# Count matrix of a graph kernel: the strips unrolled on three engines, and table entries read 14 at a time

### What does this kernel compute?

```python
def _segment_sum(src, seg, n):
    return jax.ops.segment_sum(src, seg, n)
...
s = jax.ops.segment_sum(x[src], dst, num_segments=N_NODES)   # layer 0, twice
deg = jax.ops.segment_sum(jnp.ones(...), dst, num_segments=N_NODES)
...
msg_in = jnp.concatenate([h[dst], h[src], e], axis=1)        # layer 2: e = edge_attr_128
act_e = msg_in @ Wm.T + bm
a = jax.ops.segment_sum(act_e, dst, num_segments=n_nodes) / denom
...
h = _aggregate(feature, src, dst, n)                         # layer 3, twice
```

### What was edited?

The loop of 49 rounds of two strips becomes, on SyncE, a loop of 7 rounds of 14 strips. On VectorE, PE and ScalarE there is no loop over strips any more: 98 copies of the strip's code follow each other, with the strip's number a constant, and 14 table entries are read ahead of every 14 copies. The inner loop over the visits of a strip stays. The other stage that uses `windows` is called with the old count of two.

```diff
--- before.py
+++ after.py
@@ -24,6 +24,7 @@
 D = 128
 WIN = 32
 NWIN = -(-N // WIN)
+ATONCE = 14
 NPAD = NWIN * WIN
 KB = -(-N // P)
 ROWS = KB * P
@@ -300,17 +301,28 @@
         return bounded(self.nc, self.eng.snap(self.reg), self.most)
 
 
-def windows(m, eng, wins, body):
+def windows(m, eng, wins, body, count=2):
 
 
     nc = m.nc
     lo, end = Held(m, eng, "lo", NG - 1), Held(m, eng, "end", NG)
-    with eng.Fori(0, NWIN, 2) as w0:
-        entries = window_entries(nc, eng, wins, bounded(nc, eng.snap(w0), NWIN - 2), 2)
-        for u, entry in enumerate(entries):
+    with eng.Fori(0, NWIN, count) as w0:
+        entries = window_entries(nc, eng, wins, bounded(nc, eng.snap(w0), NWIN - count), count)
+        for j, entry in enumerate(entries):
             lo.set(entry & 255)
             end.set(entry >> 8)
-            body(bounded(nc, eng.snap(w0 + u), NWIN - 1), u, lo.value, end.value)
+            body(bounded(nc, eng.snap(w0 + j), NWIN - 1), j % 2, lo.value, end.value)
+
+
+def every_window(m, eng, wins, body):
+
+
+    lo, end = Held(m, eng, "lo", NG - 1), Held(m, eng, "end", NG)
+    for first in range(0, NWIN, ATONCE):
+        for j, entry in enumerate(window_entries(m.nc, eng, wins, first, ATONCE)):
+            lo.set(entry & 255)
+            end.set(entry >> 8)
+            body(first + j, (first + j) % 2, lo.value, end.value)
 
 
 def window_entries(nc, eng, wins, first, count):
@@ -393,7 +405,7 @@
                     n.add(1)
                     due.add(8)
 
-            windows(m, sp, d["wins"], body)
+            windows(m, sp, d["wins"], body, ATONCE)
             sp.wait_ge(arrived[1], (n.value >> 1) * 16 + 8)
             sp.wait_ge(arrived[0], ((n.value + 1) >> 1) * 16)
             sp.sem_inc(attrs, 2)
@@ -418,7 +430,7 @@
                                             ALU.is_equal).then_inc(dots, 1)
                     n.add(1)
 
-            windows(m, dve, d["wins"], body)
+            every_window(m, dve, d["wins"], body)
             dve.wait_ge(emptied, NWIN + 2)
             vector(dve, nc.vector.tensor_reduce(most[:], d["bound"][:], AX.X, ALU.max))
 
@@ -455,7 +467,7 @@
                 with pe.Fori(pe.snap(lo + 1), end):
                     visit(u, False)
 
-            windows(m, pe, d["wins"], body)
+            every_window(m, pe, d["wins"], body)
             tensor(pe)
 
         @block.scalar
@@ -476,12 +488,11 @@
                 waited(act, past_act)
                 act.dma_start(d["se"][bass.ds(w * WIN, WIN), :], seg[:, u, :]).then_inc(stored[u], 16)
 
-            with act.Fori(0, NWIN, 2) as w0:
-                entries = window_entries(nc, act, d["wins"], bounded(nc, act.snap(w0), NWIN - 2), 2)
-                for u, entry in enumerate(entries):
+            for first in range(0, NWIN, ATONCE):
+                for j, entry in enumerate(window_entries(nc, act, d["wins"], first, ATONCE)):
                     more.greatest((entry >> 8) - (entry & 255), 1)
                     visits.add(more.value)
-                    evacuate(bounded(nc, act.snap(w0 + u), NWIN - 1), u)
+                    evacuate(first + j, (first + j) % 2)
             for u in range(2):
                 act.wait_ge(stored[u], 16 * NWIN // 2)
```

### What did one profiled run look like?

How to read it: one execution, slowest core, us unless ns; L and a number is a source line. 1 busy time by engine, 2 the same in 40 slices (tenths; PEclk the granted TensorE clock), 3 DMA queues, 4 the chain that set the end, 5 groups by cost and what they waited for, 6 DMA issues and landing times. The chain is left out here.

```text
span 2595.0 us, 38504 instructions
## 1 busy us (share of the span) xinstructions
PE 2022.8 (78%) x7982; PEld 816.1 (31%) x8092; DVE 1715.5 (66%) x3530; ACT 771.2 (30%) x1532; POOL 796.0 (31%) x854
## 2 busy tenths in 40 slices
PE   4877777766979967787876867777772888998998
PEld 2333333323436621121211211111110444544454
DVE  5877777767875559998898988889892342432112
ACT  1011222221100135555555545555451111211000
POOL 3000000000000007777777777777775000000000
PEclk8999999997998965555556556565555999999998
DMA  2222222212122210101101011111111432230200
GB/s 87 81 77 76 76 74 76 73 53 77 58 82 61 65 19 15 18 17 20 20 17 20 16 20 19 18 20 17 20 18 27 128 105 79 67 90 26 64 26 25
DMA packets 204272, 126.39 MB, mean 49 GB/s; under 512 B 34044, under 2 KB 203646, under 8 KB 204236
## 3 DMA queue, kind: packets, MB, share of 16 engines
q1 hardware_dynamic: 170758, 109.55, 14.7%
q0 software_dynamic: 25600, 13.16, 3.4%
q10 hardware_dynamic: 7878, 3.22, 0.5%
HBM read 95.69 MB, written 30.14 MB: 48 GB/s over the span
## 5 line engine op out<-in xcount | busy, mean ns | idle before, releaser
L1366 POOL DMA_INDIRECT g_parts<-heads,at_rowno x800 | 765.2, 957 | 284.0 <-issue 255.0
L1413 PE MATMUL at_s_ps<-at_none,at_identb 128*128 128x448 bf16 x700 | 371.1, 530 | 243.8 <-ACT g_parts L1452 139.9
L809 PE MATMUL g_agg<-g_AT,g_parts 128*128 (+1 forms) x2625 | 525.7, 361 | 40.5 <-PEq L874 31.4
L1414 PE MATMUL at_s_ps<-at_ajp,at_pick 12*128 12x448 bf16 x700 | 369.0, 527 | 0.0
L809 PEld LDWEIGHTS g_agg<-g_AT,g_parts 128*128 128x128 bf16 x2625 | 259.6, 100 | 298.0 <-issue 37.1
L413 DVE TENSOR_SCALAR bd_hot_hd<-bd_codes,bd_shifts,gi_places 128x800 bf16<-128x800 int16 x586 | 282.9, 483 | 0.0
L441 PE MATMUL bd_cnt_ps<-bd_hot_hd,bd_hot_lo 128*128 128x512 bf16 x477 | 182.4, 389 | 100.8 <-DVE bd_hot_hd L413 72.4
L412 DVE TENSOR_SCALAR bd_hot_lo<-bd_low,gi_lows 128x128 bf16<-128x128 int16 x586 | 147.4, 252 | 149.3 <-issue 110.9
L1452 ACT COPY at_S<-at_s_ps 128x448 f32<-128x448 f32 x350 | 181.6, 532 | 159.7 <-PE at_s_ps L1414 110.2
L1413 PEld LDWEIGHTS at_s_ps<-at_none,at_identb 128*128 128x128 bf16 x700 | 73.4, 105 | 490.8 <-ACT g_parts L1452 239.9
L1452 ACT COPY g_parts<-at_s_ps 128x448 f32<-128x448 f32 x350 | 181.0, 531 | 129.0 <-PE at_s_ps L1414 122.0
(11 more groups left out here) (346 smaller groups left out, 2026.7 us busy)
## 6 DMA issues: line engine op xcount, KB each, us to landing
bd_ring<-in_edge_attr SPq DMA_DIRECT2D x293, 128.0 KB, 2.1
g_parts<-heads,at_rowno POOLq DMA_INDIRECT x800, 2.4
g_parts<-ptab SPq DMA_DIRECT2D x12, 672.0 KB, 5.8
ptab<-g_stage SPq DMA_DIRECT2D x14, 336.0 KB, 2.9
c_inv<-inv SPq DMA_DIRECT2D x14, 224.0 KB, 3.1
c_xT<-xT SPq DMA_DIRECT2D x14, 224.0 KB, 2.7
g_meT<-meT SPq DMA_DIRECT2D x14, 224.0 KB, 2.5
g_ind<-ind SPq DMA_DIRECT2D x14, 224.0 KB, 4.6
```

Source lines behind the costliest of these rows:

```text
L809: ins = nc.tensor.matmul(out, d["parts"][:, k, part, :], d["AT"][:, k, bass.ds(c * CH, CH)], start=(k == 0 and part == 0), stop=(k == KB - ...
L1366: nc.gpsimd.indirect_dma_start(G[:, k, :], None, heads, bass.IndirectOffsetOnAxis(ap=rowno[:, k:k + 1], axis=0)).then_inc(q[f"gath{half}"] ...
L1413: nc.tensor.matmul(s_ps[n % SIDES][:, 0:CH], identb[:], none[:, cols], start=True, stop=False)
L1414: nc.tensor.matmul(s_ps[n % SIDES][:, 0:CH], pick[:, h, :], ajp[:, cols], start=False, stop=True).then_inc(q["smm"], 1)
```

### What were the times without the change?

| | |
|---|---|
| time, median of 3 runs | 2595.97 us (2594.7 to 2600.52) |
| profiled execution, its own time | 2596.88 us |
| span of its profile | 2595.0 us |
| PE busy in the span | 2022.8 us (78%) |
| VectorE busy in the span | 1715.5 us (66%) |
| ScalarE busy in the span | 771.2 us (30%) |
| 190 to 320 us: PE, VectorE, ScalarE busy of 130 us | 101.60, 96.65, 24.63 us |

### Faster or slower?

Run time went down by 0.82%.

The changed kernel takes 2576.41 us (median of 4, 2571.79 to 2578.45) against 2596.02 us before: ratio 0.9918, 95% interval 0.9901 to 0.9934, so 0.8% or about 20 us faster. The forecast was 2556 us, 40 us faster.

What follows compares the result with a forecast made beforehand. VectorE's comparison stream was taken to bound the count-matrix stage, about 534 of 2595 us. Reads -50, address arithmetic -10, longer reads +14 and code fetch +6 gave -40 us: 2556 us, range 2500 to 2610.

Steps and rivals of the forecast that it cites:

- SyncE runs eight slots ahead and does not bind: Count-matrix stage, SyncE's loads: claimed to run eight slots ahead and not bind; no time charged.
- VectorE's long gaps were the table reads with the loop around them: VectorE, count-matrix stage: gaps of 1.55 and 1.57 us once in two strips, where the loop closes and entries are read.
- the 1.2 us that the forecast gave a read with its loop: Count-matrix stage: each read with its loop costs about 1.2 us; 42 fewer reads save 50 us if mainly round trips.
- The sum for the three engines, -40 us: Whole forecast: -50 for reads, -10 for address arithmetic, +14 for longer reads, +6 for code, giving -40 us.
- the 6 us put down for code: Count-matrix stage: bringing in the unrolled code, 98 copies on three engines, mostly ahead of use, costs 6 us.
- The stage's end reached the kernel's end: Barrier ending the count-matrix stage: what the stage saves was claimed to reach the kernel's end.
- The price of longer reads: Table reads with twelve more entries each: estimated 2 us a read, 14 us in all.
- The way to the other side: Inner loops across two code pieces wait for fetches, 2.1 us in half of 98 strips; batching gives nothing: 2689 us; slower 0.22.

### Why was the prediction right in direction and twice too large?

**Main cause.** VectorE, PE and ScalarE did gain what was forecast, but SyncE became the pace of the stage and kept about half of it back. With SyncE's loads left out of both kernels (the ring filled with ones), the same unrolling took the time from 2593.1 to 2551.4 us, 42 us; with SyncE in place it took it from 2596.0 to 2576.4 us, 20 us. With SyncE in place but its visit shortened from about 1.57 to 1.36 us, by taking every load from the same rows, the changed kernel took 2556.5 us. So of the 25 us that the changed kernel loses to SyncE, 20 came back when SyncE had fewer instructions to work through for a load, while the loads stayed as many and as large and landed in 2.1 instead of 2.2 us. Taken as ratios to the kernel before, which was timed beside each, it is 18 of 23 us. The other 5 us stay open.

**The step that failed** is "SyncE runs eight slots ahead and does not bind". The ring has eight slots, but a ring's depth says only how far ahead the loader may run, not how far it does. SyncE needed almost as long for its 293 visits as everything else: with its old loop beside the three unrolled engines the 293 visits took 524 us, just as long as the three old engines took without SyncE, against 530 us when both were old. Before the change SyncE crept from 1 or 2 visits ahead to 5 or 6 in the course of the stage; that could have been counted in the old trace, by setting its loads beside VectorE's visits. After the change it was only 1 ahead for long stretches (116 of the 293 visits), which is the least that PE's wait allows.

**Steps that held.** VectorE's long gaps were the table reads with the loop around them: the issue idle of VectorE fell from 98.0 to 26.8 us. Of the 1.2 us that the forecast gave a read with its loop, mainly as one round trip, the read itself was less than half: in the trace 48 reads of two entries took 0.54 us each, 26 us in all, and the six reads of 14 that stand in their place took 3.2 or 1.3 us each, 14 us in all. The reads thus account for 12 of the 71 us that went; the rest is the loop's branches and register arithmetic, or lies now under waits for PE. The sum for the three engines, -40 us, stands beside 42 us measured without SyncE, and in part that is luck: the longer reads cost some 8 us less than forecast and the 6 us put down for code can't be seen in VectorE's idle time, so by an estimate from these numbers the savings were some 12 us smaller than summed. The stage's end reached the kernel's end but for 4 us.

**The price of longer reads** was put at 2 us more a read, 14 in all. Without SyncE, VectorE stands idle for 3.5 us at one read of 14 entries and 1.7 to 2.2 us at the next, in turn, against 1.55 us for two entries before. Beyond the 0.3 us of a plain strip change the six reads inside the stage cost about 3 x 3.2 + 3 x 1.4 = 14 us in all, less than the 7 x 3.2 = 22 us of the forecast. In the full kernel the price is paid twice at every second read: there SyncE stood still for 5.0 us with no stock ahead, PE and VectorE waited, and VectorE's own read of 3.7 us came only after that.

**The way to the other side**, that inner loops cut by a piece of code would stall on a fetch, did not happen. About 40 instruction packets came in during the stage where 2 had come before, yet VectorE's idle time without a cause in the profile fell. The Trainium skill, Runtime: NRT & Kernel Launch, section "Instruction fetch mechanics", says that the sequencer fetches the next block while it executes the current one, so that crossing a block is mostly hidden; the trace agrees, with 26.8 us of issue idle left in which the reads of 14 are included.

**Why both halves were needed.** With SyncE's old loop the other three gained 0.14%; with the other three's old loops SyncE's new one gained nothing that can be told (ratio 1.0008, 0.9998 to 1.0018). Two streams of nearly equal length, 524 us each where the other did not hold them, have to be shortened together. SyncE got shorter by much less than its 49 removed reads, some 0.9 us each, promise. Six new stops took about 15 us back; SyncE's waits for a load to land grew by about 5 us; the rest lies mainly in visits of some strips that take 0.1 to 0.2 us longer than before, and with SyncE unrolled they do so too. Why is open.

### What carries over to other kernels?

An engine that only issues loads shows no busy time and can still be the pace: before a faster consumer is priced, count in the trace how many loads the issuer is ahead and whether that grows or shrinks. A ring of eight slots covered the 2.2 us that a load takes to land here, but not the 1.57 us a visit of the instructions with which SyncE issues it. Where a loop on several engines carries the same overhead, look at the issuer as well: here fewer instructions for each load gave about 20 us, and unrolling the issuer's loop of strips gave nothing clear (2573.4 against 2576.4 us).

### What did the runs show of the hardware?

A load of edge attributes with its address from registers, two waits, a branch on parity and the loop's own counting takes SyncE about 1.57 us, of which the issue itself is 0.39 us; leaving out the minimum and the address of the source saves 0.21 us.

A read of 14 table entries into registers does not cost the same each time. The reads on VectorE, 45 to 570 us, of the kernel before (two entries) and of the changed one (14 entries; shortest, median and longest in ns):

```profile
L318 DVEq TENSOR_LOAD <-gi_wins x48: 533/536/553, 90.9 to 566.1; - x48
L330 DVEq TENSOR_LOAD <-gi_wins x6: 1323/2262/3186, 188.4 to 501.5; - x6
```

Timeline of VectorE in the changed kernel without SyncE, at the second and third read of the stage:

```profile
184.79 0.25 DVE L392 TENSOR_SCALAR bd_hot_lo<-bd_low,gi_lows 128x128 bf16<-128x128 int16 x1 [3.48 <-issue]
...
258.18 0.26 DVE L392 TENSOR_SCALAR bd_hot_lo<-bd_low,gi_lows 128x128 bf16<-128x128 int16 x1 [1.71 <-issue]
```

The dear reads are the second, fourth and sixth of the seven, on VectorE and SyncE alike, although one is unrolled and the other loops. Reads begin 56 bytes apart in the table, so it may be how the entries lie; no run moved them. The Trainium skill, Runtime: NRT & Kernel Launch, section "Instruction fetch mechanics", puts TENSOR_LOAD, as the runtime uses it, at about 200 ns a register even for many, by which 14 would take an estimated 2.8 us. The trace agrees in part: the dear reads of the table come near that with 3.2 us, the cheap ones lie at half of it with 1.3 us.

After the long stop that ended at 187 us TensorE's granted clock was lower. Stretches of the changed kernel (busy us of PE, PEld, DVE, ACT, POOL, then the clock):

```profile
170.00:184.00 14.00, 12.68 (x68) 5.11 (x68) 11.87 (x45) 2.13 (x6) 0.00 (x0) 1.00 0.29 86
187.00:191.00 4.00, 3.28 (x12) 1.33 (x12) 0.23 (x1) 0.22 (x1) 0.00 (x0) 0.58 0.24 70
```

A mean of 0.58 is close to the lower level, 1.2 of 2.4 GHz; the 512-column matmul then took 0.61 instead of 0.39 us. Before it PE had stood idle for 3.28 us. SyncE was late in those microseconds, so no time is put down to it.
